# Two layers of attention, experts and a state-space scan on one core: the front of the first scan ordered by halves, inside the end of head 8

## What was changed

The first scan's four products with `W_in` go by halves of the sequence (both chunks of the first half, then both of the second), and TensorE makes them between head 8's two projections instead of behind them. Silu and the step sizes follow the same order, and the step sizes of the first half wait for two Silus instead of four. The products for B and C now stand ahead of the logits, and VectorE copies them before its first softplus pass. ScalarE takes the logarithm behind block 3 of head 9 instead of ahead of head 9, and VectorE's four remaining passes come behind blocks 1, 2, 4 and 5 instead of 1, 2, 3 and 4.

```diff
+        BY_HALVES = (0, 2, 1, 3)
@@ ScalarE
             def front():
                 take_transposed(2)
-                inner(0, range(4))
+                inner(0, BY_HALVES)
                 step_parts(0)
                 step_exponent(0)
-                logarithm(0)
@@
                 front()
-                head(FIRST - 1, False, True, split=False, after={1: (lambda: skip(0),), 7: (lambda: first_decay(0, 0),)})
+                head(FIRST - 1, False, True, split=False, after={
+                    1: (lambda: skip(0),), 3: (lambda: logarithm(0),), 7: (lambda: first_decay(0, 0),)})
@@
-                for q in steps:
-                    act.wait_ge(s_up, 8 * b + q + 1)
+                for k, q in zip(sorted(steps), steps):
+                    act.wait_ge(s_up, 8 * b + k + 1)
@@
-                for q in range(4):
-                    act.wait_ge(s_dp, 4 * b + q + 1)
+                for k, q in enumerate(range(4) if b else BY_HALVES):
+                    act.wait_ge(s_dp, 4 * b + k + 1)
@@ TensorE
-            def head_end(g, b, h, between=None, turned=None):
+            def head_end(g, b, h, between=None, turned=None, projected=None):
...
                 project(g, h, 0)
+                if projected:
+                    projected()
                 pe.wait_ge(s_we, 2 * g + 1)
                 project(g, h, 1)
@@
                 if b:
-                    head_end(HEADS, 1, 0, lambda: transposes(2))
+                    def inner_products():
+                        pe.wait_ge(s_ue, 2 * HEADS + 2)
+                        inner(0, BY_HALVES)
+
+                    head_end(HEADS, 1, 0, lambda: transposes(2), None, inner_products)
                     front()
@@
             def step_sizes(b):
-                pe.wait_ge(s_ue2, 16 if b else 4)
-                for q in range(4):
+                for k, q in enumerate(range(4) if b else BY_HALVES):
                     c, hf = q // 2, q % 2
+                    if k % 2 == 0:
+                        pe.wait_ge(s_ue2, 16 if b else 2 + k)
@@
             def front():
                 pe.wait_ge(s_wsc, 16 * 8)
-                inner(0, range(4))
                 step_sizes(0)
+                bc_rows(0)
                 logits(2)
-                bc_rows(0)
@@ VectorE
+                bc_copy()
                 sizes = step_parts(0)
-                bc_copy()
                 head(FIRST - 1, False, True, beside=routing(1), after={
-                    **{i + 1: (part,) for i, part in enumerate(sizes)},
+                    **{i: (part,) for i, part in zip((1, 2, 4, 5), sizes)},
                     7: (lambda: first_drive(0, 0), lambda: combine_first(1))})
```

## What the kernel has to compute

```python
# two layers on x of shape (2, 1024, 128), float32
xn = _layernorm(x)
x = x + attention(xn, 8 heads, causal, shared keys and values) + experts(xn, 14 experts, top 1)
xn = _layernorm(x)
x = x + _L1_attn_ref(xn, ...) + experts(xn, 8 experts, top 2)

def _L1_attn_ref(x, W_in, W_delta, b_delta, W_B, W_C, A_log, D_param, W_out):
    x_and_res = x @ W_in
    u, res = (x_and_res[..., :d_inner], x_and_res[..., d_inner:])   # d_inner = 256
    u = jax.nn.silu(u)
    delta = jax.nn.softplus(u @ W_delta + b_delta)
    Bm = u @ W_B                                                    # 16 states
    Cm = u @ W_C
    A = -jnp.exp(A_log)
    def step(h, inp):
        d_t, B_t, C_t, u_t = inp
        dA = jnp.exp(d_t[..., None] * A)
        h = dA * h + d_t[..., None] * B_t[:, None, :] * u_t[..., None]
        y_t = jnp.einsum('bdn,bn->bd', h, C_t)
        return (h, y_t)
    ...
    y = jnp.swapaxes(ys, 0, 1) + u * D_param
    y = y * jax.nn.silu(res)
    return y @ W_out
```

## Baseline

| | us |
|---|---|
| time, median of 3 runs | 749.39 (746.76 to 749.64) |
| the profiled execution's own time | 751.28 |
| its span | 749.4 |
| PE busy | 661.6 (88%) |
| DVE busy | 529.3 (71%) |
| ACT busy | 423.6 (57%) |
| POOL busy | 251.7 (34%) |
| mean granted clock of TensorE, as a share | 0.957 |

### Profiler output for the unedited kernel

How to read it: one execution, slowest core, us unless ns; L and a number is a source line. 1 busy time by engine, 2 the same in 40 slices (tenths; PEclk the granted TensorE clock), 3 DMA queues, 4 the chain that set the end, 5 groups by cost and what they waited for, 6 DMA issues and landing times. The chain is left out here.

```text
span 749.4 us, 11241 instructions
## 1 busy us (share of the span) xinstructions
PE 661.6 (88%) x3446; PEld 466.4 (62%) x3446; DVE 529.3 (71%) x784; ACT 423.6 (57%) x874; POOL 251.7 (34%) x195
## 2 busy tenths in 40 slices
PE   3978999999999889987899999998779789889575
PEld 1855776767776886534565666665526778788223
DVE  6156343444431332619989999999989899999998
ACT  1145655656652346575877788775837566666320
POOL 0012112212110004300044434443113867788783
PEclk9999999999997799999999999999979899999798
DMA  8500000000050792103279999979782455454113
GB/s 287 170 4 12 4 7 11 14 11 8 1 180 0 247 351 57 29 7 88 88 176 199 218 213 231 220 195 248 216 201 67 142 160 149 151 148 128 33 45 81
DMA packets 61535, 89.94 MB, mean 120 GB/s; under 512 B 7697, under 2 KB 36114, under 8 KB 61490
## 3 DMA queue, kind: packets, MB, share of 16 engines
q1 hardware_dynamic: 41330, 57.89, 25.2%
q0 software_dynamic: 9408, 26.22, 16.6%
q10 hardware_dynamic: 10752, 5.24, 2.3%
HBM read 54.60 MB, written 14.81 MB: 93 GB/s over the span
## 5 line engine op out<-in xcount | busy, mean ns | idle before, releaser
L1626 DVE TENSOR_REDUCE nmax<-PS 128x1 f32<-128x128 f32 (+7 forms) x128 | 96.3, 753 | 108.9 <-PE PS L1054 108.2
L1082 PE MATMUL PS<-ROOM 128*128 128x512 f32 (+3 forms) x384 | 141.7, 488 | 0.5 <-ACT ROOM L714 0.5
L714 ACT COPY ROOM<-PS 128x512 f32<-128x512 f32 (+1 forms) x192 | 86.2, 485 | 89.4 <-PE PS L1066 88.7
L721 ACT ACTIVATE ROOM<-PS,nmax 128x128 f32<-128x128 f32 (+7 forms) x128 | 96.0, 750 | 29.9 <-DVE nmax L1626 28.0
L1066 PE MATMUL PS<-CST,ROOM 128*128 128x128 f32 x576 | 86.1, 277 | 5.5 <-ACT ROOM L714 5.5
L568 POOL DMA_DIRECT2D ROOM<-ROOM x32 | 28.7, 896 | 175.4 <-DVE ROOM L1714 175.4
L1082 PEld LDWEIGHTS PS<-ROOM 128*128 128x128 f32 x384 | 65.3, 191 | 29.8 <-issue 26.3
L1051 PE MATMUL PS<-LATER 128*128 128x512 f32 (+2 forms) x192 | 75.2, 502 | 7.5 <-ACT ROOM L721 4.3
L1066 PEld LDWEIGHTS PS<-CST,ROOM 128*128 128x128 f32 x576 | 64.6, 142 | 27.0 <-issue 17.4
L533 POOL DMA_INDIRECT rows_in<-XN,slot x48 | 71.3, 1485 | 27.7 <-DVE slot L1534 14.4
L547 POOL TENSOR_TENSOR QL<-ROOM,QH 128x512 fp32r<-128x512 f32 x16 | 20.3, 1268 | 168.9 <-ACT QH L689 168.9
(11 more groups left out here) (185 smaller groups left out, 1261.8 us busy)
## 6 DMA issues: line engine op xcount, KB each, us to landing
ROOM<-bc_rows SPq DMA_DIRECT2D x32, 512.0 KB, 4.8
ROOM<-ROOM POOLq DMA_DIRECT2D x32, 512.0 KB, 6.6
LATER<-in_w SPq DMA_DIRECT2D x48, 256.0 KB, 2.7
ROOM<-in_w SPq DMA_DIRECT2D x32, 321.0 KB, 4.3
rows_in<-zero SPq DMA_DIRECT2D x20, 256.0 KB, 3.2
X<-GA POOLq DMA_DIRECT2D x12, 256.0 KB, 8.4
LATER<-rows_in SPq DMA_DIRECT2D x24, 128.0 KB, 2.6
rows_out<-ROOM ACTq DMA_DIRECT2D x24, 128.0 KB, 2.2
```

The source lines that it names most:

```text
L714: nc.scalar.copy(dst, src).then_inc(s_ed, 1)
L721: nc.scalar.activation(PR[:, s, 0:nk], sc[:, 0:nk], ACT.Exp, bias=nmax[:, i % 4:i % 4 + 1], accum_out=rsum[:, i:i + 1]).then_inc(s_ex, 1)
L1082: r = mm(PS[:, 6, lo:BANK], V[:, j, :], PT[:, 4 * group + j, lo:BANK], start=j == 0, stop=True, skip_group_check=True)
L1626: nc.vector.tensor_reduce(nmax[:, i % 4:i % 4 + 1], sc[:, 0:(i + 1) * P], AX_X, ALU.max, negate=True).then_inc(s_nm, 1)
```

## Expected

The prediction took TensorE to bound the front and VectorE everything from head 9 on. Its terms, -3.5 + 1.1 + 0.5 = -1.9 us, took 749.4 to about 747.5 us, range 745.2 to 749.8.

## On the chip

About level: a run takes 0.33% less time than it did.

| | before | with the change |
|---|---|---|
| time, median of 20 runs, us | 750.59 (746.76 to 753.8) | 748.2 (745.3 to 751.02) |
| ratio to before | | 0.9967, 95% interval 0.9953 to 0.9981 |
| span of the profiled execution, us | 749.4 | 744.9 |
| its own time, us | 751.28 | 746.69 |
| PE, DVE, ACT busy, us | 661.6, 529.3, 423.6 | 657.2, 529.8, 423.6 |

The kernel is 0.33% faster, about 2.5 us (0.0033 of 750.6), with an interval of 1.4 to 3.5 us. Ratios and their intervals are formed from the fast runs alone, so they need not be the quotients of the medians, which count every run.

A forecast was written before the change was run, and what follows sets the result against it.

The forecast's parts named there:

- The gaps of TensorE: Front before head 9: closing gaps of 1.22, 0.69 and 1.84 us brings head 9's first maximum about 3.5 us earlier.
- The gain passes through the heads: From head 9 on: VectorE's largest wait sums to only 8.7 us in 207, so an earlier start mostly reaches the end.
- The logarithm's cost to VectorE: Head 9, behind block 3: VectorE stands ready near 348.3, the logarithm ends near 349.4, so VectorE idles about 1.1 us.
- the reload of the exponential's table: Head 9, block 4: it delays that block's exponential by about 2 us, which VectorE's passes should hide.
- The late B row: Head 9: the product with u ends later against the first drive, so the first B row may land some 0.5 us late.
- The forecast's rival: Head 9: block 4's late exponential and the late B row each stop VectorE 2 to 3 us more, giving about 751 us.

## Afterwards

### Why the prediction was right, and what was wrong inside it

The main cause of the gain is the front of the first scan: with three gaps of TensorE closed (1.22, 0.69 and 1.84 us), head 9's first maximum comes 3.93 us sooner (counted, as all intervals here, from the start of head 8's first projection), and placing the logarithm inside head 9 gives 1.36 us of that back. What is left, 2.57 us, is the 2.58 by which ScalarE reaches head 10 sooner, and it agrees with the ratio of 0.9967 (2.5 us of 750.6). In a second series of runs the same kernel's ratio was 0.9929 (5.3 us, interval 3.4 to 7.3); its trace has the same 3.93 and 2.58 us, so the traces do not explain the larger figure.

- **The gaps of TensorE (forecast 3.5 us, measured 3.93).** The inner products fill the wait for the projection's bank, Silu by halves hides the second one, and the logits run while the B and C rows are copied. The forecast gave 3.75 us, the sum of the gaps, as the most that could come, and kept back a quarter of a microsecond of it for VectorE's first softplus pass. TensorE in fact came to head 9 4.02 us sooner, and VectorE lost 0.1 of that: copy, pass and maximum stand back to back at 327.31, 328.45 and 329.58 us. With only the products by halves between the two projections the first maximum came 2.22 us sooner; the reordered B and C rows added 1.70.
- **The gain passes through the heads (right, with one exception).** With the eight step size products made twice the first maximum came 6.88 us later and the kernel took 5.6 to 8.5 us more. From the third scan to the 24th VectorE took 130.77 to 130.83 us in all eight traces, so what stands at the third scan stands there still. The exception is the start of head 10, below.
- **The logarithm's cost to VectorE (forecast 1.1 us, measured 0.35 + 0.94 = 1.29, and 1.27 in one wait in the second trace).** The mechanism was as said: block 3's exponential, a table load of 1.28, the logarithm of 1.91, and VectorE there first. The forecast also said that the reload of the exponential's table would make block 4's exponential about 2 us late, and that VectorE's passes would hide it. It was 2.2 us late against the first maximum, and VectorE came to block 6, whose scores wait for that exponential, without a wait. With the logarithm put back ahead of head 9 the third pass waited for nothing and the first scan came 2.06 us sooner in the first pair of traces, 1.66 in the second.
- **The late B row (forecast +0.5 us, counted in the sum): this step failed.** The wait itself is there, 0.73 and 0.33 us in the two traces of the change, but it costs nothing. The prediction had VectorE setting the pace from head 9 on, so that each of its waits would count. At the start of head 10 ScalarE sets it: a cast of 3.59 us ahead of head 10's exponentials keeps TensorE idle for 2.89 us, and VectorE's next maxima wait for scores, in all 0.65 us ahead of the third scan with the change and 1.65 us without it. The cast starts 3.39 or 3.40 us behind the start of block 7's maximum in all eight traces, and the B row's wait comes behind that maximum. Without the row's wait, with the logarithm put back ahead of head 9, VectorE waited longer for the scores in head 10, 1.34 us instead of 0.65.

  So what counts is when VectorE reaches block 7's maximum and ScalarE with it the cast, and there the logarithm's place costs 1.36 us (48.46 against 47.10), or 1.38 in the old front (52.42 against 51.04), nearly all of it VectorE's waits for scores and logarithm (1.29 and 1.26 us). No run shortened the cast; that it is the bound is read from these waits. Without the row's term the sum would have been -2.4 by the forecast's own numbers, and it is -2.57 by the measured ones.

The forecast's rival, that block 4's late exponential and the late B row would each stop VectorE for 2 to 3 us more and make the kernel slower than before, did not come: the first cost no wait and the second 0.73 us that nothing depended on.

The Trainium skill, page "ScalarE: Activation LUTs", section "What ACT_TABLE_LOAD costs", gives 1283 ns for the load itself and about 2.66 us for the whole switch with a drain. The traces agree with the first: the load took 1.28 us. They differ on the whole: the read of the accumulator that comes before it starts at 339.82 us and takes 0.19, the load starts at 340.03, and the logarithm at 341.33, so the switch cost 1.3 us, and the measurement decides.

What stays open: whether the part with the logarithm costs time at the end. The traces show 1.36 us at the cast, but by the times the two orders differ by 0.0011 in ratio on one chip, with intervals of 0.0052 and 0.0074 in width (the medians differ by 2.1 us). Also open is why the second series of runs gave 5.3 us. The earlier B and C rows without the halves were not tried.

### What to carry to other kernels

Count a gain where the next bound takes over: the engine that sets the pace can change for only a few microseconds (here one cast on ScalarE between two heads), and a wait of another engine just before that place is free. When work is taken out from in front of a stage, look first whether anything waited for it: here nothing waited for ScalarE in front of head 9 (with the logarithm taken out of the old front it stood idle there for 3.4 us), and inside the head the logarithm kept VectorE waiting. For changes of a few tenths of a per cent, intervals from a common event in the traces tell kernels apart that the times cannot: here head 8's first projection alone started anywhere from 310.2 to 315.1 us, in code that no kernel of this study changed.

### What the runs showed of the hardware

After the same idle time of 2.89 us at the start of head 10 TensorE had its full clock in one execution, and little more than half of it in another. The stretch behind the cast before, and then after (us, busy time of PE, PEld, DVE, ACT, POOL, then the granted clock, DMA share, GB/s):

```profile
365.00:368.30 3.30, 3.29 (x13) 2.50 (x14) 2.75 (x4) 3.30 (x8) 0.99 (x1) 0.53 0.00 0
```

```profile
360.20:363.50 3.30, 2.35 (x13) 1.64 (x14) 3.30 (x4) 3.30 (x8) 0.71 (x1) 1.00 0.00 0
```

A granted clock of 0.53 is nearly the lower level of 1.2 GHz, 1.00 is 2.4 GHz. The first eight transposes took 1.86 us at the one and 1.09 at the other, and from the cast to the third scan it was 11.59 against 11.19 us. The second trace of the whole change, the same kernel, had 0.59 over 364 to 368 us after an idle time of 2.77 us, and 11.69, so this part belongs to the execution. Over all eight traces the stretch took 11.19 to 12.00 us. The Trainium skill, page "TensorE: Matmul & The Clock Gate", section "What's actually happening", gives these two levels. The rows fit it, if the mixed figures 0.53 and 0.59 are averages over a stretch with both in it.

The accumulating DMA of the scan's outputs held VectorE for anything from nothing (two traces of eight) to 3.7 us, in kernels that do the same there. The two waits over 3 us stand about 202 and 210 us behind head 8's first projection, the four of 0.6 to 1.8 us at 233 to 236. It is the largest spread behind the front.
